# Logits out of PSUM in one VectorE pass with the row maximum, dispatch weights scaled on GpSimd, in a soft mixture-of-experts layer

## The edit

The copy of the logits from PSUM to `lsb` moves from ACT to DVE, as one operation that adds a zero and keeps the maximum of the row, the second half starting from the maximum of the first. The separate row maxima go, and both rows' negated maxima come from one operation after the second half. DVE still forms the reciprocal of the sums, and POOL scales `dT`; in POOL's program the scalings stand between the `yd` operations and ahead of the weight splits.

```diff
 # POOL
-                for b in range(G):
+                def disp_yd(b):
                     n, k = g * G + b, b % 2
...
+                def disp_scale(i):
+                    e0 = i % 2 * HE
+                    pool.wait_ge(drinv_ready, g * IT + i + 1)
+                    apart(pool)
+                    for q in range(2):
+                        for e in (e0 + 2 * q, e0 + 2 * q + 1):
+                            m = nc.gpsimd.tensor_scalar(dT[:, e, :], dT[:, e, :], drinv[:, e:e + 1], 1.0,
+                                                        ALU.mult, ALU.mult)
+                        m.then_inc(dT_scaled, 1)
+
+                disp_yd(0)
+                disp_scale(0)
+                disp_yd(1)
+                disp_scale(1)
+                for i in range(2, IT):
+                    if i in (2, 4):
+                        disp_yd(i // 2 + 1)
+                    disp_scale(i)
 
                 for q in range(3):
                     split_w1(0, q)
 # ACT
-            def disp_lsb(g, i):
...
-                for r in range(R):
-                    act.wait_ge(logits_ready, (g * IT + i) * R + r + 1)
-                    copy(lsb[:, b % 2, r, i % 2 * HM:(i % 2 + 1) * HM], bank(r)).then_inc(lsb_ready, 1)
...
             def disp_cexp(g, b, rs=range(R)):
                 n = g * G + b
                 for r in rs:
-                    act.wait_ge(cneg_ready, n * R + r + 1)
+                    act.wait_ge(cneg_ready, n * R + R)
 # DVE
-            def disp_max(g, b, link, rs=range(R)):
...
+            def disp_lsb(g, i, link):
...
+                for r in range(R):
+                    dve.wait_ge(logits_ready, (g * IT + i) * R + r + 1)
+                    apart(dve)
+                    nc.vector.tensor_tensor_reduce(
+                        lsb[:, b % 2, r, i % 2 * HM:(i % 2 + 1) * HM], bank(r), zero[:, :].to_broadcast([P, HM]),
+                        1.0, -BIG if i % 2 == 0 else cmx[:, 0, r:r + 1], ALU.add, ALU.max,
+                        cmx[:, i % 2, r:r + 1]).then_inc(lsb_ready, 1)
+                if i % 2 == 1:
+                    dve.wait_ge(lsb_ready, (g * IT + i + 1) * R)
+                    nc.vector.tensor_scalar(cneg[:, b % 2, :], cmx[:, 1, :], -1.0, None, ALU.mult).then_inc(cneg_ready, R)
...
             def disp_scale(g, i, link):
...
-                link(nc.vector.reciprocal(drinv[:, s], dtot[:, s]))
-                for q in range(2):
-                    for e in (e0 + 2 * q, e0 + 2 * q + 1):
-                        m = nc.vector.tensor_scalar(dT[:, e, :], dT[:, e, :], drinv[:, e:e + 1], None, ALU.mult)
-                    m.then_inc(dT_scaled, 1)
+                if i >= 2:
+                    dve.wait_ge(dT_scaled, (g * IT + i - 1) * 2)
+                nc.vector.reciprocal(drinv[:, s], dtot[:, s]).then_inc(drinv_ready, 1)
...
                 link = Link(disp_link, SETUP_LINKS + g * L_LINKS)
+                disp_lsb(g, 0, link)
+                disp_lsb(g, 1, link)
                 disp_maxT(g, 0, link)
                 disp_yT(g, 1)
                 disp_scale(g, 0, link)
                 disp_split_y(g, 0)
                 disp_maxT(g, 1, link)
+                disp_lsb(g, 2, link)
                 disp_d(g, 0)
-                disp_max(g, 0, link)
                 disp_scale(g, 1, link)
...
                     if i + 2 < IT:
                         disp_scale(g, i + 2, link)
-                    if 0 < i < IT - 3:
-                        disp_max(g, (i + 1) // 2, link, [1 - i % 2])
-                    if i == IT - 2:
-                        disp_max(g, G - 1, link)
+                    if i + 3 < IT:
+                        disp_lsb(g, i + 3, link)
```

More of the change, by code:

```diff
@@ L131, in vit_tower @@
         pcls = keep("pcls", [P, 2, R])
-        cmx = keep("cmx", [P, R])
-        cneg = keep("cneg", [P, R])
+        cmx = keep("cmx", [P, 2, R])
+        zero = keep("zero", [P, 1])
+        cneg = keep("cneg", [P, 2, R])
         csum = keep("csum", [P, G * R])
@@ L261, in vit_tower @@
         dT_exp = sem("dT_exp")
+        drinv_ready = sem("drinv_ready")
         dT_scaled = sem("dT_scaled")
@@ L1019, in disp_cexp @@
                 for r in rs:
-                    act.wait_ge(cneg_ready, n * R + r + 1)
+                    act.wait_ge(cneg_ready, n * R + R)
                     nc.scalar.activation(cexp[:, b, r, :], lsb[:, b % 2, r, :], ACT.Exp,
-                                         bias=cneg[:, r:r + 1],
+                                         bias=cneg[:, b % 2, r:r + 1],
                                          accum_out=csum[:, b * R + r:b * R + r + 1]).then_inc(cexp_ready, 1)
@@ L1126, in group @@
                 attn_cls(g, G - 1)
-                disp_lsb(g, 0)
-                disp_lsb(g, 1)
                 disp_yT(g, 1)
@@ L1131, in group @@
                 disp_y(g, 0)
-                disp_lsb(g, 2)
                 disp_d(g, 0)
@@ L1159, in group @@
                         disp_cexp(g, 1, [1])
-                    if i + 3 < IT:
-                        disp_lsb(g, i + 3)
                     if i % 2 == 0 and i // 2 + 1 < G:
@@ L1302, in _ @@
             nc.vector.memset(xcls_hi[:, :, :].bitcast(f32), 0.0)
+            nc.vector.memset(zero[:, :], 0.0)
             nc.vector.memset(xcls_lo[:, :, :].bitcast(f32), 0.0)
@@ L1482, in attn_res @@
                 link(m)
-            L_LINKS = 61 - 2 * 2 * G
+            L_LINKS = 29
             def disp_norm(g, half, link):
@@ L1524, in disp_yT @@
                     .then_inc(yT_split, 1)
-            def disp_max(g, b, link, rs=range(R)):
[L1527 to L1534, removed]
+            def disp_lsb(g, i, link):
+                b = i // 2
+                if b >= 2:
+                    dve.wait_ge(lT_ready, (g * IT + i - 3) * 2)
+                    dve.wait_ge(cexp_ready, (g * G + b - 1) * R)
+                if b == 1:
+                    dve.wait_ge(attn_ready, (g + 1) * G)
+                for r in range(R):
[8 more added lines that the diff above has]
+                    nc.vector.tensor_scalar(cneg[:, b % 2, :], cmx[:, 1, :], -1.0, None, ALU.mult).then_inc(cneg_ready, R)
+                else:
+                    dve.wait_ge(lsb_ready, (g * IT + i + 1) * R)
             def disp_maxT(g, i, link):
```

## What the kernel has to compute

```python
xn = rmsnorm(x, norm_gamma)
sn = rmsnorm(slot_embeds, slot_norm_gamma)
logits = jnp.einsum('bnd,esd->bnes', xn, sn)
dispatch = jax.nn.softmax(logits, axis=1)                       # over tokens
combine = jax.nn.softmax(logits.reshape(b, n, e * s), axis=-1)  # over slots
slots = jnp.einsum('bnd,bnes->besd', xn, dispatch)
h = jnp.einsum('besd,edh->besh', slots, w1) + b1[None, :, None, :]
h = jax.nn.gelu(h, approximate=False)
eo = jnp.einsum('besh,ehd->besd', h, w2) + b2[None, :, None, :]
eo = eo.reshape(b, e * s, DIM)
out = jnp.einsum('bmd,bnm->bnd', eo, combine)
```

## Baseline

| what | value |
|---|---|
| median of 3 runs | 1450.09 us |
| lowest and highest | 1445.42 and 1450.34 us |
| the profiled execution's own time | 1445.42 us |
| its span | 1443.6 us |
| mean granted TensorE clock | 0.973 |
| PE busy | 1312.7 us, 91% of the span |
| DVE busy | 1003.4 us, 70% |
| ACT busy | 829.1 us, 57% |
| POOL busy | 392.9 us, 27% |
| share of the chain that ended last | PE 73%, DVE 13%, ACT 8%, issue 4% |

### Profiler output for the unedited kernel

One profiled execution on the slowest core, in us unless ns is written; L12 is line 12 of the kernel. 1 busy time (PEld: TensorE's weight loads), 2 busy tenths in 40 slices (PEclk: granted clock), 3 DMA queues, 4 the chain that ended last, 5 costly groups with the idle time before them and its releaser, 6 DMA issues.

```text
span 1443.6 us, 25587 instructions
## 1 busy us (share of the span) xinstructions
PE 1312.7 (91%) x8205; PEld 1159.3 (80%) x8205; DVE 1003.4 (70%) x1919; ACT 829.1 (57%) x1659; POOL 392.9 (27%) x315
## 2 busy tenths in 40 slices
PE   5877989999988889999998798999999787999998
PEld 4766768888887668888898676888889676889888
DVE  6677867767837886777766796786784797443443
ACT  3146876556525776555544686566553587655552
POOL 0002125444102104445300212444410211544420
PEclk9989999999999999999999999999999999999999
DMA  4000024343100003434200002434400001333310
GB/s 154 22 1 1 1 83 136 102 127 117 48 32 1 1 30 123 127 111 134 88 16 18 1 1 88 139 102 129 127 28 30 1 1 44 110 94 98 98 38 30
DMA packets 90403, 94.99 MB, mean 66 GB/s; under 512 B 6804, under 2 KB 82120, under 8 KB 90312
## 3 DMA queue, kind: packets, MB, share of 16 engines
q1 hardware_dynamic: 90312, 93.90, 21.0%
HBM read 86.03 MB, written 4.21 MB: 63 GB/s over the span
## 4 chain that ended last, share of the span: by engine, by line
PE 73%; DVE 13%; ACT 8%; issue 4%; DMA 1%; SPq 1%; DVEq 0%; ACTq 0%
PE ps L493 23%; PE ps L495 22%; PE ps L494 21%; PE ps L498 6%; PE ps L512 2%; ACT dT L1035 1%; DVE tmx L1541 1%; DVE d_lo L1221 1%; ACT d_hi L866 1%; DVE cmx L1532 1%; DVE slot_lo L1572 1%; DVE dT L1557 1%; ACT cexp L1021 1%; DMA xrow<-in_x_dram 1%; DVE yT_lo L1221 1%
## 5 line engine op out<-in xcount | busy, mean ns | idle before, releaser
L493 PE MATMUL ps<-w_hi,hT_lo 128*128 128x256 f32 x1024 | 293.9, 287 | 3.3 <-DVE hT_lo L1221 2.3
L495 PE MATMUL ps<-w_hi,hT_hi 128*128 128x256 f32 x1024 | 289.6, 283 | 0.0
L494 PE MATMUL ps<-w_lo,hT_hi 128*128 128x256 f32 x1024 | 289.2, 282 | 0.0
L444 POOL TENSOR_TENSOR w_lo<-w_in,w_hi 128x512 fp32r<-128x512 f32 x128 | 164.9, 1290 | 295.2 <-ACT w_hi L866 295.2
L1063 ACT ACTIVATE ps<-ps,b1T 128x512 f32<-128x512 f32 x256 | 168.0, 656 | 126.1 <-PE ps L495 126.0
L1221 DVE TENSOR_TENSOR hT_lo<-ps,hT_hi 128x512 fp32r<-128x512 f32 x256 | 173.8, 686 | 86.1 <-ACT hT_hi L866 75.6
L449 POOL TENSOR_TENSOR w_lo<-w_in,w_hi 128x512 fp32r<-128x512 f32 x128 | 165.6, 1294 | 243.4 <-DVE w_hi L1586 243.4
L493 PEld LDWEIGHTS ps<-w_hi,hT_lo 128*128 128x128 f32 x1024 | 195.2, 191 | 27.9 <-DVE eo_f L1593 11.0
L493 PE MATMUL ps<-slot_hi,w_lo 128*128 (+1 forms) x512 | 204.7, 400 | 0.2
L495 PE MATMUL ps<-slot_hi,w_hi 128*128 (+1 forms) x512 | 203.0, 396 | 0.0
L494 PEld LDWEIGHTS ps<-w_lo,hT_hi 128*128 128x128 f32 x1024 | 195.4, 191 | 9.2
(11 more groups left out here) (279 smaller groups left out, 2802.4 us busy)
## 6 DMA issues: line engine op xcount, KB each, us to landing
w_in<-in_L_ffn_w_dram SPq DMA_DIRECT2D x256, 256.0 KB, 2.9
xrow<-in_x_dram SPq DMA_DIRECT2D x14, 768.0 KB, 5.0
b_b<-in_L_ffn_b_dram SPq DMA_DIRECT2D x32, 128.0 KB, 3.0
out_dram<-hres SPq DMA_DIRECT2D x16, 256.0 KB, 2.1
gray<-gray SPq DMA_DIRECT2D x28, 112.0 KB, 2.4
x_p<-in_x_dram SPq DMA_DIRECT2D x2, 768.0 KB, 4.9
sn_n<-n_L_ffn_slot_embeds_dram SPq DMA_DIRECT2D x1, 1024.0 KB, 9.3
gray<-gray SPq DMA_DIRECT2D x28, 15.0 KB, 2.2
```

Of the source, the lines that this page charges most:

```text
L444: nc.gpsimd.tensor_tensor(w1_lo[:, q, :, :], w1_in[:, q % 2, :, :], w1_hi[:, q, :, :].bitcast(f32), ALU.subtract).then_inc(w1_split, 1)
L493: nc.tensor.matmul(o, w_lo, x_hi, start=first, stop=False, skip_group_check=shared)
L494: nc.tensor.matmul(o, w_hi, x_lo, start=False, stop=False, skip_group_check=shared)
L495: return nc.tensor.matmul(o, w_hi, x_hi, start=False, stop=last, skip_group_check=shared)
```

## Measured

The edit cost 2.8% of the run time.

The changed kernel took 1489.37 us (median of 4 runs, 1488.49 to 1491.34); the kernel before took 1450.21 us beside it. The ratio is 1.0275, with a 95% interval of 1.0249 to 1.0300: slower by 39 us.

What follows compares the result with a forecast made beforehand. It took PE as near its limit in the middle of dispatch, with slack at both ends; 0.7, 1 and 1 us made some 3 us a group, 12 in all, giving 1438 us, between 1423 and 1452.

Steps and rivals of the forecast that it cites:

- 0.7 us at the start of each group: Start of dispatch: 0.7 us a group won; row maxima were said to hold back the combine exponentials there by 0.6 us.
- The sizes: Dispatch operations: fused DVE pass estimated at 0.7 to 0.8 us, four scalings on POOL at 1.6 to 2.6 us.
- the rival that was named: Fused pass 1.2 us or POOL scaling twice its estimate: DVE or POOL paces eight iterations, about 1466 us; slower given 0.13.
- The middle: Middle of each group's dispatch: 1 us won; little more possible, as PE is busy 15.2 of 16 us.
- The end: End of each group's dispatch: 1 us won, from 3.7 us of delays removed less 2.7 taken back.
- The later weight load: End of dispatch: next weight load moves about 5 us later behind POOL's last scaling; ACT waits for it before the combine exponentials.

## Review

### Why the prediction was wrong

The forecast was 1438 us, from 1423 to 1452; the kernel took 1489.37, 2.75% over the kernel before. The forecast's three terms, 0.7 us a group won at the start, 1 in the middle and 1 at the end, add up to 10.8 us for the four groups; it took them as 12.

The main cause is the place of the fused copy in DVE's fixed order at the start of dispatch. The first half of the logits is copied behind the last image's attention residual, so PE, which may not overwrite the banks, stands idle 3.9 us in each group and runs much of the next logits at the lower clock; the copies of the third half hold back the first low part of the dispatch weights by 1.4 us. With the first copies moved ahead of the residual, where DVE had been waiting, the kernel took 1473.2 us; with the others moved behind that low part as well, and nothing else changed, 1460.4 us. So 29 of the 39 us came back.

- **The step that failed** is that the change would win 0.7 us at the start of each group. In the second group the stretch from the first `yT_hi` to the third `d_hi` lost 10.9 us (5.65 + 0.93 + 2.95 + 1.38). The forecast weighed the copy by its duration on DVE and by the row maxima it replaces, and didn't ask what DVE does ahead of it. Before, ACT made that copy at 123.35 us, and the chain that ended last didn't pass through it: of ACT's copies, only one later pair in each group lay on it, 1.1 us long. Whether DVE would be as free at that moment had to be read from DVE's own program.
- **The clock** is part of that step and stood in no term. In the second group, after 3.86 us of idle time, seven matmul starts lie 0.43 us apart and two 0.31 and 0.34, where 0.24 is usual: about 1.5 us of the 5.65. The rest is the idle time. Between the first two `d_hi` it is the same: of the 2.95 us, 1.4 are a longer idle time (4.00 against 2.62) and about 1.5 the lower clock behind it.
- **The sizes** were right: the fused pass takes 0.69 or 0.75 us (0.7 to 0.8 estimated), four scalings on POOL 1.84 us, or 2.32 when DVE disturbs the first (1.6 to 2.6 estimated). So the rival that was named, a fused pass of 1.2 us or a scaling at twice its estimate, did not happen; the loss came by another way.
- **The middle** of a group was forecast to win 1 us and won 0.4 (33.16 to 32.78, from the third `d_hi` to the seventh): PE was already near its limit there.
- **The end** was forecast to win 1 us and won 0.8 (1.13 won from the seventh `d_hi` to the eighth, 0.31 lost to the first gelu). The later weight load came much as foreseen: it was issued 6.35 us ahead of the last `d_hi` before, and is issued 0.23 behind it now, 6.6 us later where about 5 were forecast, and ACT waits for it ahead of the combine exponentials. ACT's timeline of the changed kernel:

```profile
208.89 1.02 ACT L887 ACTIVATE d_hi<-ps 128x1024 fp32r<-128x1024 f32 x1 [2.55 <-PE ps L519]
211.84 0.63 ACT L887 ACTIVATE w_hi<-w_in 128x512 fp32r<-128x512 f32 x1 [1.93 <-DMA w_in<-in_L_ffn_w_dram]
212.38 1.13 ACT L1031 ACTIVATE cexp<-lsb,cneg 128x1024 f32<-128x1024 f32 x1
```

- **POOL's part** is no loss. The scaling alone on POOL, with ACT's copy kept, took 0.9989 of the time before. With the fused copy on DVE, putting the scaling back on DVE cost 13 us more (1502.6 against 1489.4), and 12 more with the copies in better places (1472.4 against 1460.4): then each step's copy stands behind the scaling on DVE, and PE waits for it, up to 3.6 us at a time.

What stays open is the last 0.6%, 9.6 us with the copies moved. In the second group that kernel still takes 3.2 us more than before. It loses 1.6 us between the first two `d_hi`: PE idles 2.62 us ahead of the slot matmuls as it did before, but seven of them then start 0.43 us apart, where before they started 0.24 apart. It loses 1.4 between the next two. The kernel with the scaling alone on POOL loses as much in both places, and wins most of it back later. Why the clock falls there in these two kernels and not before wasn't tried. It loses 1.1 us ahead of the first `d_hi`, where DVE makes two fused passes ahead of the first maximum over tokens, and 0.5 in the experts, as all profiled kernels with the fused copy do; no run explains it. Besides, the first group's dispatch begins 1.4 to 5.9 us later in all profiled kernels with the fused copy, at a lower granted clock in the stretch from 85 to 115 us (0.83 to 0.90 against 0.92); why the clock differs there wasn't tried, and part of it may be spread between executions, as the profiled execution before is 4.8 us faster than that kernel's median.

### What to carry to other kernels

When an operation moves to another engine, its duration is the smaller question: find what stands ahead of it in that engine's program, what this waits for, and who waits for the moved operation. Here the receiving engine waited for PE, and PE for the engine. Draw the order of both programs at the ends of a stage, where two stages' work mixes; and when the new engine now holds two links of the same step, expect that one will stand behind the other, whichever way round.

### What the runs showed of the hardware

DVE and POOL can disturb each other where both work from SBUF, in both directions. A DVE operation on 4 columns from two SBUF tiles takes 0.16 us alone and 0.78 beside a POOL operation; and beside a DVE operation from two SBUF tiles (0.69 us) POOL's four scalings take 2.32 us instead of 1.84, with one of 0.99. DVE's and POOL's timelines of the changed kernel:

```profile
141.77 0.69 DVE L1226 TENSOR_TENSOR y_lo<-yd,y_hi 128x512 fp32r<-128x512 f32 x1
...
144.65 0.78 DVE L1561 SCALAR_TENSOR_TENSOR tneg<-tmx,nlclsT 128x4 f32<-128x4 f32 x1
```

```profile
141.85 2.32 POOL L481 TENSOR_SCALAR dT<-dT,drinv 128x256 f32<-128x256 f32 x4 [12.94 <-DVE drinv L1572]
144.14 1.27 POOL L467 TENSOR_TENSOR yd<-y,yc 128x512 f32<-128x512 f32 x1
```

Passes that take one operand from PSUM were not stretched: `d_lo` took 1.21 to 1.23 us in the changed kernel, five times beside POOL's work and 27 times without it. The Trainium skill, "GPSIMD Engine Reference", section "Specifications", says that POOL shares its SBUF interfaces with VectorE and contends with DVE operations that have two SBUF inputs; the trace agrees, with 0.78 against 0.16 us.

An idle PE has a second price. In the changed kernel it idles 3.87 us ahead of the second logits; the granted clock is 1.00 from 126 to 132 us and 0.57 from 132 to 136, and matmuls of 512 columns start 0.43 us apart, the level of 1.2 GHz, and then 0.24, that of 2.4 GHz. With the copies moved this idle time is gone, and the granted clock from 128 to 138 us, where the second logits then lie, is 1.00. The Trainium skill, "TensorE: Matmul & The Clock Gate", section "Part 1: The HAM clock gate", says that an idle TensorE falls to the lower of these two levels; the trace agrees, with 0.43 against 0.24 us. An idle time of 2.62 us ahead of the slot matmuls was followed by either: in the second group by 0.24 us in the kernel before and by 0.43 with the copies moved.
